# A four-layer graph network on one core: one sum of layer 1b taken column by column, and two VectorE operations of the last pass in another place

### What is the reference?

```python
def gcn_conv(x, W, b, src, dst, n):          # layer 1: called twice, with self-loops
    h = x @ W
    norm = dinv[src] * dinv[dst]             # dinv = deg ** -0.5
    agg = jax.ops.segment_sum(h[src] * norm[:, None], dst, num_segments=n)
    return agg + b

h = relu(gcn_conv(x, W1, b1, ...));  out = gcn_conv(h, W2, b2, ...)
...
# layer 3, and the LayerNorm of the whole
h = x @ lin_w.T + lin_b + out
h = ln_gamma * (h - mu) * rsqrt(var + 1e-5) + ln_beta
x = _layernorm(x + h)
```

### Which lines change?

In layer 1b ScalarE scales by the square of the root (`cDD`), and VectorE replaces one addition and one multiplication over 1,280 elements by ten fused operations of 128 elements, a * cD + y. The square is computed earlier, ahead of layer 1a. The load of the next projected rows waits for the fused operations instead of the addition. In the last pass the product with gamma and the sum with bet4 stand ahead of the reciprocal instead of behind it.

```diff
+        squared = sem("squared_roots_ready")
-        w3 = node_pass("y a v x_T xT_in proj scaled z_out msg")
+        w3 = node_pass("y v x_T xT_in proj scaled z_out msg")
 ...   # sync engine, layer 1b
-                    wait(sp, w3["a"], t - U + 1)
+                    wait(sp, w3["v"], t - U + 1)
                     sp.dma_start(yt3[:, q, :], Y1[t]).then_inc(xin_in[q], 16)
 ...   # ScalarE, layer 1b
                     for c in range(C):
                         last = nc.scalar.activation(yt3[...c...], yt3[...c...],
-                                                    ACT.Copy, scale=cD[:, bass.ds(b * C + c, 1)])
+                                                    ACT.Copy, scale=cDD[:, bass.ds(b * C + c, 1)])
+            act.wait_ge(squared, 1)
 ...   # VectorE, ahead of layer 1a
+            nc.vector.tensor_tensor(cDD[:, :], cD, cD, ALU.mult).then_inc(squared, 1)
 ...   # VectorE, ahead of layer 1b
-            link(nc.vector.tensor_tensor(cDD[:, :], cD, cD, ALU.mult))
+            dve.wait_ge(squared, 1)
 ...   # VectorE, layer 1b
-                    nc.vector.tensor_tensor(at3[:, q, :], at3[:, q, :], yt3[:, q, :], ALU.add).then_inc(w3["a"].sem, 1)
+                    for k in range(C):
+                        a = at3[:, q, k * D:(k + 1) * D]
+                        last = nc.vector.scalar_tensor_tensor(out=a, in0=a, scalar=cD[:, b * C + k:b * C + k + 1],
+                                                              in1=yt3[:, q, k * D:(k + 1) * D], op0=ALU.mult, op1=ALU.add)
+                    last.then_inc(w3["v"].sem, 1)
                 if live(c):
                     ...   # L1136: adds the bias, z_out
-                if live(b):
-                    wait(dve, w3["a"], b + 1)
-                    nc.vector.tensor_tensor(g3(at3[:, q, :]), g3(at3[:, q, :]), per_col(cD, b), ALU.mult).then_inc(w3["v"].sem, 1)
 ...   # VectorE, last pass
+                if live(b):
+                    wait(dve, p6["y"], b + 1)
+                    nc.vector.tensor_tensor(g3(y6[:, m, :]), g3(y6[:, m, :]), per_feature(g4B),
+                                            ALU.mult).then_inc(p6["gam"].sem, 1)
+                    wait(dve, p6["x_T"], b + 1)
+                    nc.vector.tensor_tensor(g3(xin6[:, m, :]), g3(xin6[:, m, :]), per_feature(e4B),
+                                            ALU.add).then_inc(p6["xb"].sem, 1)
                 if rounds(i):
                     wait(dve, p6["sd"], i + 1)
                     ...
                     nc.vector.reciprocal(both["rs"][:, r, :], both["sd"][:, r, :]).then_inc(p6["scale"].sem, 1)
-                if live(b):
-                    ...   # the same two operations
```

More of the change, by code:

```diff
@@ L1306, in low_nodes @@
                     return last
[L1307 to L1312, removed]
                 if live(b):
@@ L1319, in p6_body @@
                                             ALU.add).then_inc(p6["xb"].sem, 1)
+                if rounds(i):
+                    wait(dve, p6["sd"], i + 1)
+                    wait(dve, p6["y"], min(i - U + 1, NB))
+                    wait(dve, p6["o_out"], i - LAG - U + 1)
+                    wait(dve, p6["o_low"], i - LAG - U + 1)
+                    nc.vector.reciprocal(both["rs"][:, r, :], both["sd"][:, r, :]).then_inc(p6["scale"].sem, 1)
                 if live(i - LAG):
```

### What did one profiled run look like?

The page is one execution under the profiler, slowest core; times in us unless marked ns, Lnnn a source line. Parts: engine busy times, 40 slices in busy tenths (PEclk is TensorE's granted clock), DMA queues, the critical chain, the costliest instruction groups (busy, mean ns, idle before and its releaser), DMA issues. The chain is left out here.

```text
span 5605.0 us, 86394 instructions
## 1 busy us (share of the span) xinstructions
PE 3776.0 (67%) x26030; PEld 3230.6 (58%) x26030; DVE 4826.1 (86%) x10875; ACT 3512.7 (63%) x8535; POOL 3650.5 (65%) x2658
## 2 busy tenths in 40 slices
PE   6789774017777677776455556888676767677775
PEld 1189761007777677776455555888555555455553
DVE  8979679029999699997988886999999999699998
ACT  0033110019999877775766764555688888588888
POOL 6767777867888768887688887999566666100000
PEclk9889995559999999999666667999888888899998
DMA  7899999989999999998999998999888887555554
GB/s 275 291 336 393 354 346 250 241 229 377 382 382 381 321 298 312 313 313 243 364 342 352 346 349 266 365 366 365 302 250 250 254 253 219 159 203 203 203 203 153
DMA packets 615390, 1653.82 MB, mean 295 GB/s; under 512 B 116899, under 2 KB 269472, under 8 KB 614940
## 3 DMA queue, kind: packets, MB, share of 16 engines
q1 hardware_dynamic: 339018, 1198.44, 59.2%
q0 software_dynamic: 191296, 141.86, 15.3%
q10 hardware_dynamic: 84626, 308.14, 13.9%
HBM read 887.50 MB, written 760.59 MB: 294 GB/s over the span
## 5 line engine op out<-in xcount | busy, mean ns | idle before, releaser
L1381 PE MATMUL ps<-ident,big 128*128 128x128 f32 x6664 | 913.6, 287 | 846.4 <-ACT big L710 251.5
L1381 PEld LDWEIGHTS ps<-ident,big 128*128 128x128 f32 x6664 | 792.3, 148 | 891.4 <-issue 868.2
L1389 PE MATMUL ps<-weight,big 128*128 128x128 f32 x7840 | 1000.4, 282 | 82.4 <-DVE big L1181 71.6
L1389 PEld LDWEIGHTS ps<-weight,big 128*128 128x128 f32 x7840 | 945.7, 197 | 123.0 <-issue 121.3
L532 POOL DMA_INDIRECT edge_sums<-scatter_rows,scatter_index x392 | 685.4, 1748 | 133.1 <-issue 116.8
L1407 PE MATMUL ps<-ident,edges_key 128*128 128x128 f32 x1176 | 284.9, 331 | 619.0 <-DVE same_target L1066 521.0
L1407 PEld LDWEIGHTS ps<-ident,edges_key 128*128 128x128 f32 x1176 | 145.1, 157 | 745.6 <-DVE same_target L1066 603.6
L636 ACT ACTIVATE big<-ps 128x1280 f32<-128x1280 f32 (+2 forms) x392 | 411.5, 1050 | 251.2 <-PE ps L1389 158.0
L1454 PE MATMUL ps<-big,same_target 128*128 128x128 f32 x2352 | 476.8, 320 | 135.8 <-ACT scatter_rows L616 134.4
L1457 PE MATMUL ps<-scatter_rows,same_target 128*128 128x128 f32 x3104 | 566.6, 314 | 0.0
L517 POOL DMA_INDIRECT big<-layer_sums,edges_index x392 | 436.6, 1114 | 163.5 <-issue 108.6
(11 more groups left out here) (193 smaller groups left out, 10482.0 us busy)
## 6 DMA issues: line engine op xcount, KB each, us to landing
big<-state SPq DMA_DIRECT2D x294, 640.0 KB, 7.4
state<-big SPq DMA_DIRECT2D x196, 640.0 KB, 8.1
edge_sums<-zeros ACTq DMA_DIRECT2D x196, 512.0 KB
big<-edge_sums SPq DMA_DIRECT2D x196, 512.0 KB, 5.6
big<-in_x_dram SPq DMA_DIRECT2D x194, 512.0 KB, 7.6
projected_1a<-big SPq DMA_DIRECT2D x98, 640.0 KB
big<-projected_1a SPq DMA_DIRECT2D x98, 640.0 KB, 8.4
projected_1b<-big SPq DMA_DIRECT2D x98, 640.0 KB
```

The lines of the kernel that those rows point to most:

```text
L1381: last = nc.tensor.transpose(out[:, g - cols[0], :], a[:, g * D:(g + 1) * D], ident[:, :])
L1389: last = nc.tensor.matmul(out[:, g, :], a[:, g * D:(g + 1) * D], weight[:, :], start=True, stop=True)
```

### How fast was the old version?

| what | value |
|---|---|
| median of 3 runs | 5614.41 us (5604.29 to 5660.73) |
| profiled execution: its time, its span | 5607.12 us, 5605.0 us |
| busy: VectorE, ScalarE, TensorE, GpSimd | 86%, 63%, 67%, 65% |
| layer 1b: first to last start of L1140 | 1962.1 to 2607.1 us |
| last pass: first to last start of L1315 | 4830.6 to 5589.5 us |
| layer 1b, VectorE: L1126, L1133, L1136, L1140, mean of one | 1471, 1472, 1475, 1475 ns |
| `same_target`, L1066 (all passes) | 1216 ns |
| last pass, VectorE: L1312 (reciprocal), L1315 (gamma), L1318 (bet4) | 252, 1160, 1211 ns |
| last pass, ScalarE: busy in 4840 to 5590 us | 658.55 us |

### What was predicted before the run?

The prediction took VectorE to bound both layer 1b and the last pass. From 5614 us it took 12 us for layer 1b and 30 us for the last pass, giving 5572 us, range 5545 to 5606 us.

### Faster or slower?

Run time went up by 0.94%.

| | before | changed |
|---|---|---|
| median of 12 runs | 5613.22 us (5595.77 to 5669.27) | 5676.30 us (5671.61 to 5691.23) |
| ratio, 95% interval | | 1.0094 (1.0061 to 1.0128) |
| profiled execution: time, span | 5607.12, 5605.0 us | 5688.72, 5687.0 us |
| layer 1b, first to last start of the scaling from PSUM (L1126, now L1129) | 647.0 us | 755.4 us |
| last pass, first to last start of the gamma product (L1315, now L1313) | 758.9 us | 729.1 us |

The times of the kernel before lie at two levels, seven at 5596 to 5614 us and five at 5659 to 5669 us; the last experiment shows where a difference of this size can come from.

The account below looks back on a forecast made before the run.

Parts of the forecast that it names:

- The last pass: Last pass: gamma product and bet4 sum fill VectorE's idle 0.42 us a step; 30 us counted of at most 41.
- the part kept back: Last pass: reciprocal ends about 2 us later, leaving ScalarE 0.6 us of slack, so 30 of 41 us counted.
- The price of the fused operations: Layer 1b, VectorE: 0.26 us for each fused operation of 128 elements, 2.6 us for ten, against 2.80 us removed.
- the term of layer 1b: Layer 1b: VectorE saves 0.2 us a step, 20 us over 98 steps, of which 12 us were counted.
- The 8 us: Layer 1b: held back from VectorE's 20 us because GpSimd's issues may become the limit, leaving 12 us.
- The rival that was named: Layer 1b's small operations cost 0.34 us each, last pass gives nothing: 5673 us; chance of over 1% slower 0.05.

Follow-up runs that it names:

- the last experiment: The kernel before with only the square of the roots computed ahead of layer 1a instead of ahead of layer 1b; median 5653.63 us, ratio 0.9974.

### Why was the prediction wrong: GpSimd's issues were taken for work of a fixed length?

The forecast was 5572 us, 5545 to 5606, with a saving of 12 us in layer 1b and of 30 us in the last pass. Measured were 5676.3 us against 5613.2 before.

**The last pass was right in its mechanism and its total, not in the reason for the part kept back.** The forecast said that the gamma product and the bet4 sum would fill the 0.42 us in which VectorE waited for ScalarE's root, 30 us of at most 41. The pass took 729.1 us instead of 758.9, 29.8 us less. With this half alone the profiled execution took 5574.3 us against 5605.0. The forecast kept back 11 us because ScalarE has little slack behind the late reciprocal, and this reason missed: ScalarE starts to use it 0.16 us after its end, and VectorE got back the whole 41 us of idle time. The 11 us went into VectorE's own operations, 0.10 us more in a step taken together (above all the one that reads the reciprocal, which now stands right behind it and starts 0.28 us after it). That 30 us came out so closely is in part luck.

**The price of the fused operations was right.** The forecast was 0.26 us each from two rows of another layer. A row of ten occupies 2.62 us (2205.20 to 2207.82), against 2.80 us for the two wide operations. VectorE's step in layer 1b, where nothing else holds it, is 6.55 us instead of 6.73.

**The step that failed** was the term of layer 1b, a saving of 12 us: VectorE's 20 us less 8 us for GpSimd, whose four indirect transfers a step might become the limit. The 8 us was worked out from no row, and GpSimd was taken as a limit of fixed length. In fact both engines were full before (in the 80 steps from the 11th VectorE had no gap at all and GpSimd none but the fixed one ahead of each issue; the DMA share of the stage was 1.03), and GpSimd's instructions got longer through the change. Its four issues, two gathers and two scatters, need 2 x 0.98 + 2 x 1.57 + 4 x 0.30 = 6.30 us a step when undisturbed (0.30 us is the gap ahead of each); waits come on top. Over 97 steps:

| kernel | GpSimd's waits a step | sum | measured step |
|---|---|---|---|
| before | 0.45 us | 6.75 us | 6.67 us |
| changed, one fused operation of 1280 elements instead of ten | 0.76 | 7.06 | 6.85 |
| before, with the square of the roots computed ahead of layer 1a | 1.09 | 7.39 | 7.22 |
| changed, key comparison (reads PSUM) right behind the ten | 1.29 | 7.59 | 7.39 |
| changed, ten plain additions instead of the fused ones | 1.38 | 7.68 | 7.52 |
| changed | 1.63 | 7.93 | 7.79 |

The sum lies 0.08 to 0.21 us above the step, as the scatters begin six steps late. Over the 80 steps from the 11th, where all four issues run, sum and step agree within 0.04 us in all six kernels, and GpSimd has no gap above 0.32 us in any: 6.74 us both before, 8.03 against 8.07 us in the changed one. VectorE stands idle there for 1.45 us a step in the changed kernel and for none before. With the DMA share down from 1.03 to 0.89 and TensorE busy for 460 of 630 us, no other engine in the stage is full. So the main cause of the measured outcome is this: in layer 1b the waits inside GpSimd's instructions rose from 44 to 158 us, and the stage, which GpSimd bounds in the changed kernel, from 647.0 to 755.4 us. This cost 108 us, more than three times what the last pass gave.

**What makes the waits.** An indirect-DMA instruction of GpSimd that begins while VectorE reads two SBUF tensors waits for a gap. Between two operations of 1280 elements it mostly gets in at the boundary, so that it loses 0.2 to 0.7 us on average. It doesn't always: in the kernel before with the square computed early, seven of the waiting ones passed one or two such boundaries, and a scatter took 5.11 us. Through a row of 128-element operations with no wait between them it often doesn't get in at all, nor ahead of the wide two-SBUF addition behind them, and starts with the next operation that reads PSUM, 2.1 us later on average and up to 3.4. Four runs tie this down. With the comparison that reads PSUM put right behind the ten, the moment of entry moved to its start (stage 716.7 us). With one wide fused operation instead of ten (it scales nine of the ten columns with the root of the first), the waits over 1 us fell from 73 to 20 (664.9 us). With ten plain additions in place of the fused ones, which leave the scaling out, the waits stayed (729.2 us), so it is neither the fused form nor its scalar. With a wait between each two of the ten, no GpSimd instruction begun among them waited by more than 0.15 us. In that kernel the time was given back otherwise: VectorE's own step became 7.6 us and the stage 738.1 us, while GpSimd's sum was only 7.37 us.

This agrees with the Trainium skill, page "SBUF — State Buffer", section "Who interferes with whom", by which a VectorE instruction with two SBUF inputs contends with a GpSimd instruction that reads SBUF; the indirect transfers here take their row numbers from a tile in SBUF, and 95 of their waits end where the two-SBUF row ends, within 0.03 us on average. For VectorE's two-port modes that section also says that the one that comes second is blocked for the whole instruction of the other; here the trace shows more, a wait over several of the ten instructions and the one behind them. That the row numbers are what GpSimd waits to read was inferred from that page and not tried.

**The rival that was named** (5673 us) came near the measured time for the wrong reasons: it had the small operations at 0.34 us each and the last pass giving nothing. Neither happened (0.26 us, and 30 us gained), so that it came near is luck.

**What stays open.** Of some 155 GpSimd instructions of the changed kernel that began in a row of ten, 61 waited over 1 us and the others 0.2 us at most. Of the 40 that began in its last 0.6 us 37 waited that long, of the others 24. Why one boundary lets them in and another doesn't was not found. Nor was it found what sets the level in layer 1b (647.0 us in the kernel before, 700.5 us in the one with the square computed early), and for most of VectorE's idle time in the changed kernel the trace doesn't show what ended it. Against its lower level the change costs about 70 us (median of the seven lower runs 5604.3), against the upper one about 15 us.

### What carries over to other kernels?

Where GpSimd issues gathers and scatters without a break, look at the length of each of its instructions before touching VectorE: an idle share of 20% can be nothing but the fixed gaps of 0.30 us between issues. Splitting one wide VectorE operation on two SBUF tensors into many narrow ones can save VectorE time and still slow the stage; keep such rows short, and put an operation that reads PSUM right behind them (here this took the stage from 755.4 to 716.7 us, with the wide pair it was 647.0). Work that waits for nothing can be moved ahead of an instruction that does, as in the last pass, if the consumer of the delayed result has that much slack.

### What did the runs show of the hardware that was not expected?

- An indirect scatter that takes 1.58 us undisturbed took up to 4.92 us beside a row of ten VectorE operations of 128 elements on two SBUF tensors, and up to 5.11 us beside a row of three of 1280 elements. VectorE itself wasn't slowed: 2.62 us for most rows of ten, 2.71 at most.
- Ten additions of 128 elements occupy 2.05 us, ten fused multiply-adds with a scalar from SBUF 2.62 us, and with a wait between each two 3.75 us (2200.69 to 2204.44): the fused form with its scalar costs 0.06 us more than the plain one, and a wait 0.13 us.
- Two kernels whose layer 1b has the same instructions ran it in 647 and in 700 us. VectorE's operations took the same time (median 1469 and 1479 ns), while the waits inside GpSimd's instructions were 44 and 106 us. The granted clock in 1970 to 2600 us was 1.00 and 0.95, with TensorE busy for 497 and 481 of the 630 us.
